# First blocks of a windowed attention: constant laid over masked scores by VectorE's predicated copy instead of mask matmuls

### What does this kernel compute?

```python
q_pos = starts[:, None] + jnp.arange(bs)[None, :]                    # bs = 128 queries a block
k_gpos = starts[:, None] + jnp.arange(L)[None, :] - (w - 1)          # w = 128
dist = q_pos[:, :, None] - k_gpos[:, None, :]
allowed = (dist > 0) & (dist <= w) & (k_gpos[:, None, :] >= 0)
scores = jnp.einsum('bhnqd,bhnkd->bhnqk', qb, kb) * scale
scores = jnp.where(allowed, scores, NEG)
attn = jax.nn.softmax(scores, axis=-1)
attn = jnp.where(allowed.any(-1)[None, None, :, :, None], attn, 0.0)
out = jnp.einsum('bhnqk,bhnkd->bhnqd', attn, vb)
```

### What does the change do?

The two mask matmuls of each block 0 go, and the scores start their accumulation themselves. VectorE now does a predicated copy for block 0 too, with a 0/1 mask of its own and, as data, one column of the constant broadcast over the block. Its semaphore counts every unit. In the setup two copies go and one memset comes.

```diff
-            ident_r = sb("ident_r", [P, P], f32r)
...
-            mask_first = sb("mask_first", [P, P], f32r)
+            mask_first, no_score = sb("mask_first", [P, P]), sb("no_score", [P, 1])
...
-            mask_f = spare[:, 2 * DA + D:2 * DA + D + P]
...
-                e.memset(mask_f, 0.0).then_inc(zeroed, 1)
+                e.memset(no_score[:, :], NEG)
+                e.memset(mask_first[:, :], 0.0).then_inc(zeroed, 1)
...
-                e.affine_select(out=mask_f, in_=mask_f, compare_op=ALU.is_ge, fill=NEG,
+                e.affine_select(out=mask_first[:, :], in_=mask_first[:, :], compare_op=ALU.is_ge, fill=1.0,
                                 base=0, pattern=[[-P - 1, P]], channel_multiplier=P)
...
-                e.tensor_copy(ident_r[:, :], ident[:, :])
-                e.tensor_copy(mask_first[:, :], mask_f)
...
-                    if b == 0:
-                        dve.wait_ge(score_full, UNITS * i + u + 1)
-                    else:
-                        dve.wait_ge(score_full, UNITS * i + u + 1)
-                        e.copy_predicated(out=own, mask=from_prev[:, :].bitcast(i32).unsqueeze(1).to_broadcast([P, HG, P]), data=prev
-                                          ).then_inc(score_merged, 1)
-                        dve.wait_ge(score_merged, MERGED * i + g * (T - 1) + b)
+                    dve.wait_ge(score_full, UNITS * i + u + 1)
+                    covered = from_prev if b > 0 else mask_first
+                    other = prev if b > 0 else no_score[:, :].unsqueeze(1).to_broadcast([P, HG, P])
+                    e.copy_predicated(out=own, mask=covered[:, :].bitcast(i32).unsqueeze(1).to_broadcast([P, HG, P]), data=other
+                                      ).then_inc(score_merged, 1)
+                    dve.wait_ge(score_merged, UNITS * i + u + 1)
                     e.tensor_reduce(row_max[:, g, :, b], own, AX.X, ALU.max).then_inc(score_free, 1)
...
-                    if b == 0:
-                        for par in range(2):
-                            own = SB[:, par, :].rearrange("p (t w) -> p t w", t=2)[:, :, P:WIN]
-                            e.matmul(own, ident_r[:, :], mask_first[:, :].unsqueeze(1).to_broadcast([P, 2, P]),
-                                     start=True, stop=False, skip_group_check=True)
...
                             op = e.matmul(SB[:, par, hh * WIN + lo:(hh + 1) * WIN], qS[rows, buf, tile, b * P:(b + 1) * P],
-                                          kS[rows, buf, tile, k0:k0 + w], start=(b > 0), stop=True, skip_group_check=True)
+                                          kS[rows, buf, tile, k0:k0 + w], start=True, stop=True, skip_group_check=True)
```

More of the change, by code:

```diff
@@ L398, in sandwich_kernel @@
             score_full, score_merged, score_free = sem("score_full"), sem("score_merged"), sem("score_free")
-            MERGED = G * (T - 1)
             keyed = Banks([[f"T{u}{hp}" for u in range(UNITS)] for hp in range(2)], [sem("keyed_full0"), sem("keyed_full1")],
```

### What does the profiler show before the change?

The page is one execution under the profiler, slowest core; times in us unless marked ns, Lnnn a source line. Parts: engine busy times, 40 slices in busy tenths (PEclk is TensorE's granted clock), DMA queues, the critical chain, the costliest instruction groups (busy, mean ns, idle before and its releaser), DMA issues.

```text
span 1935.0 us, 41720 instructions
## 1 busy us (share of the span) xinstructions
PE 1746.4 (90%) x12978; PEld 1429.0 (74%) x12979; DVE 1264.3 (65%) x3121; ACT 997.8 (52%) x2314; POOL 796.6 (41%) x970
## 2 busy tenths in 40 slices
PE   0699999999999999988899995999999999999994
PEld 0466666666666666655788895999999999978884
DVE  3477878888888887776667666533333333367884
ACT  0366766676667676666433333444444444434553
POOL 2045555455555554555368774000000000067773
PEclk9789989999999998898799997999999999999997
DMA  2555655655556665462265443222222222258874
GB/s 46 87 82 85 107 93 99 110 104 104 105 103 106 110 111 99 82 115 91 68 207 166 165 137 118 68 73 70 73 73 73 72 72 73 74 158 209 195 180 94
DMA packets 175902, 205.94 MB, mean 106 GB/s; under 512 B 28209, under 2 KB 142450, under 8 KB 175762
## 3 DMA queue, kind: packets, MB, share of 16 engines
q1 hardware_dynamic: 153874, 161.66, 38.1%
q0 software_dynamic: 20736, 41.96, 8.5%
q10 hardware_dynamic: 1152, 0.52, 0.2%
HBM read 84.34 MB, written 68.81 MB: 79 GB/s over the span
## 4 chain that ended last, share of the span: by engine, by line
PE 73%; DVE 8%; ACT 6%; issue 5%; POOL 4%; SPq 1%; DMA 1%; ACTq 1%; POOLq 0%; DVEq 0%
PE bank L485 5%; PE bank L487 5%; PE bank L486 5%; PE bank L2295 5%; PE bank L1530 5%; PE bank L2296 4%; PE bank L2297 4%; PE bank L1585 4%; PE bank L1550 4%; PE bank L1532 3%; PE bank L1531 3%; ACT prob L1026 3%; PE bank L2316 3%; PE bank L2318 3%; PE bank L2317 3%
## 5 line engine op out<-in xcount | busy, mean ns | idle before, releaser
L2438 POOL DMA_INDIRECT f_y<-yg_scratch,index_all x128 | 133.1, 1040 | 552.1 <-DMA yg_scratch<-b_y 513.4
L897 POOL TENSOR_SCALAR_AFFINE_SELECT prob<-prob 128x512 f32<-128x512 f32 x256 | 164.0, 641 | 396.3 <-ACT prob L1026 396.2
L1026 ACT ACTIVATE prob<-bank 128x512 f32<-128x512 f32 (+1 forms) x512 | 249.1, 539 | 117.0 <-PE bank L1572 114.4
L2186 DVE TENSOR_TENSOR b_h<-b_h,bank 128x352 f32<-128x352 f32 x136 | 70.9, 521 | 291.7 <-ACT b_h L2134 291.7
L1305 DVE COPY_PREDICATED bank<-from_prev,bank 128x512 f32<-128x512 int32 x192 | 133.0, 693 | 107.7 <-PE bank L1550 104.0
L1308 DVE TENSOR_REDUCE row_max<-bank 128x4 f32<-128x512 f32 x256 | 177.2, 692 | 28.3 <-PE bank L1550 20.9
L2295 PE MATMUL bank<-wgu_h,bxT_h 128*128 x544 | 180.5, 332 | 1.0 <-DVE bxT_l L2181 0.7
L2296 PE MATMUL bank<-wgu_l,bxT_h 128*128 x544 | 177.4, 326 | 0.0
L2297 PE MATMUL bank<-wgu_h,bxT_l 128*128 x544 | 176.5, 324 | 0.0
L2134 ACT ACTIVATE b_h<-bank 128x352 f32<-128x352 f32 x136 | 63.2, 465 | 211.2 <-PE bank L2297 211.2
L1585 PE MATMUL bank<-prob,v_sb 128*32 128x256 f32 (+1 forms) x2048 | 164.8, 377 | 0.5 <-ACT pvT L1033 0.5
(11 more groups left out here) (338 smaller groups left out, 5102.5 us busy)
## 6 DMA issues: line engine op xcount, KB each, us to landing
bx<-xg_scratch SPq DMA_DIRECT2D x136, 128.0 KB, 2.0
yg_scratch<-b_y SPq DMA_DIRECT2D x136, 128.0 KB, 1.7
kS<-qk_h SPq DMA_DIRECT2D x128, 128.0 KB, 3.9
qS<-qk_h SPq DMA_DIRECT2D x128, 128.0 KB, 5.9
x_in<-in_L_attn_x_dram SPq DMA_DIRECT2D x16, 512.0 KB, 5.1
kS<-qk_l SPq DMA_DIRECT2D x64, 128.0 KB, 4.8
qS<-qk_l SPq DMA_DIRECT2D x64, 128.0 KB, 6.7
x_res<-in_L_attn_x_dram SPq DMA_DIRECT2D x16, 512.0 KB, 4.0
```

The costliest lines, as they stand in the source:

```text
L897: op = e.affine_select(out=own, in_=own, compare_op=ALU.is_gt, fill=0.0, base=0, pattern=[[0, HG], [1, P]], channel_multiplier=-1)
L1026: e.activation(prob[:, u % SLOTS, 2 * hp:2 * hp + 2, 0:w], src[:, :, 0:w], ACT.Exp, scale=SCALE).then_inc(keyed.frees[hp], 1)
```

### How long did it take before?

| | |
|---|---|
| median of 3 runs | 1938.85 us (1935.59 to 1940.67) |
| the profiled execution's own time | 1936.79 us |
| its span in the profile | 1935.0 us |
| TensorE matmul (PE) busy | 1746.4 us, 90% |
| TensorE weight load (PEld) busy | 1429.0 us, 74% |
| VectorE (DVE) busy | 1264.3 us, 65% |
| ScalarE (ACT) busy | 997.8 us, 52% |
| GpSimd (POOL) busy | 796.6 us, 41% |
| share of PE in the chain of waits that ended last | 73% |
| share of DVE in that chain | 8% |

### Faster or slower?

The kernel now needs 0.75% more time.

| | before | after |
|---|---|---|
| median | 1939.71 us (10 runs) | 1953.63 us (1945.98 to 1964.35, 10 runs) |
| ratio after/before | | 1.0075, 95% interval 1.0052 to 1.0098 |
| profiled execution's own time | 1936.79 us | 1958.24 us |
| its span | 1935.0 us | 1956.5 us |
| its mean granted clock | 0.957 | 0.945 |

The kernel became slower by 0.75%, where 0.4% faster was forecast. First the page after: busy time and instructions of the engines, TensorE's granted clock in 40 slices, and the chain of waits by engine.

The account below looks back on a forecast made before the run. TensorE was taken to set the pace, with VectorE barely under it. 11.5 us saved from mask matmuls less 3 us for delays gave 8.5 us, so 1930.4 us, between 1920 and 1942 us.

Parts of the forecast that it names:

- TensorE sets the pace at 46.6 to 46.9 of 50 us, VectorE has room at 42.6: Where the change acts, at full clock: TensorE sets the pace; added copies bring VectorE to about 45.4 of 50 us.
- 15.4 us of matmuls removed, three pairs of four count, 11.5 us: 64 first blocks each lose a mask-matmul pair holding 0.24 us of the chain; pairs just ahead of TensorE waits give nothing.
- The copy of 0.70 us fits, since the next scores start 1.66 us later; 3 us for what is delayed: In first blocks, the copy before the bank-freeing maximum fits; later projection and key transfer take back 3 us over the program.
- The strongest way to the other side: VectorE's delays reach TensorE in 32 first blocks, 22.4 us against 15.4 saved: 1945.9 us; slower by over 0.3%, chance 0.18.
- The clock, put at nothing: For TensorE, the forecast used busy times at the full granted clock and had no term for a clock change.

### Why was the prediction wrong?

The main cause of the measured outcome is the granted clock of TensorE, which stood at half for longer with the change. At the full clock the changed kernel is the faster one: a sequence of attention takes 50.43 us instead of 50.71, about 4.5 us over 16. But it ran at a mean clock of 0.947 (median of 12 executions, 0.941 to 0.951), while the kernel before ran at 0.957 to 0.960. Time follows the clock within one kernel: the changed one took 1948.0 us at 0.951 and 1964.35 us at 0.942, and a fit through its executions gives some 15 us for 0.01. The traces give the same price: 0.01 of the mean clock is 39 us at half clock, and each us at half cost a sequence some 0.38 us, in the kernel before as in the changed one. The 0.010 of clock is so worth about 15 us; less 4.5 us that is 10 us, at the lower end of what was measured, 14 us with an interval of 10 to 19 us. In the two traces attention ended 14.7 us later (949.8 us against 935.1), with 143 us of it at half clock against 102. With the change in groups 2 and 3 alone the clock was 0.962 and the kernel took 1927.29 us; with it in groups 0 and 1 alone 0.9555 and 1950.45 us.

- **TensorE sets the pace at 46.6 to 46.9 of 50 us, VectorE has room at 42.6.** Right as an average, wrong as a ground for the rest. For 15 us of a sequence VectorE ran with one gap of 0.27 us already before (528 to 543 us), and TensorE waited for it by 0.87 and 0.43 us; the average hid that. This is the step that failed at the full clock.
- **15.4 us of matmuls removed, three pairs of four count, 11.5 us.** Too much. With the matmuls gone and nothing in their place a sequence was 0.51 us shorter, not 0.72: the two pairs outside VectorE's long stretch are worth their full 0.48 us (50.2 us with the change there alone), so the two at it, by the difference, nearly nothing.
- **The copy of 0.70 us fits, since the next scores start 1.66 us later; 3 us for what is delayed.** The copy takes 0.744 us. The next scores start 1.66 us after the maximum in group 2's first block, which was the unit read, and the copy fits in groups 2 and 3: with the change in groups 2 and 3 alone the copies cost nothing and the kernel took 1927.29 us, ratio 0.9928. In groups 0 and 1 the copy stands in VectorE's stretch without a gap, which is 21 us long after the change. With the change there alone a sequence was 0.22 us longer and the kernel took 1950.45 us, ratio 1.0063. Two things follow the copy there: the scores wait 1.24 and 1.08 us for their banks (0.87 and 0.43 before), and the gate products slide over a product of GpSimd and take 2.51 us instead of 1.86.
- **It is the place, not VectorE's load.** With as many copies of that length, but behind the maximum that frees the banks, into a tile in SBUF (and the masked part left uncovered), the kernel took 1923.94 us, ratio 0.9916. With the copies ahead of the maximum and the matmuls kept too it took 1941.94 us, ratio 1.0006: a sequence was 0.24 us longer, the clock 0.9605, and the time the same.
- **The strongest way to the other side: the copy reaches TensorE in half of the first blocks, 22.4 us of waits against 15.4 us saved.** The mechanism was right and its size close: the waits of scores on maxima grew by 24.1 us, from 30.6 to 54.7 us between 77 and 900 us of the traces, and in a full-clock sequence from 1.3 to 2.8 us, two copies' length. But other waits of TensorE shrank by 12.1 us (on GpSimd's mix from 15.5 to 5.9, on ScalarE's exponentials from 3.1 to 0.6), so by the waits alone the change would still have gained 3.4 us. It came out at 0.75% slower by a term that the prediction did not have, the granted clock.
- **The clock, put at nothing.** The prediction summed at the full clock, from stretches without a fall, and gave no reason why the clock should stay as it was. This is the step that turned a gain into a loss. In the trace of the changed kernel the clock fell to half eleven times between 75 and 860 us, before six times. From 280 us on nine of its eleven sequences have one, always 44 to 49 us behind ScalarE's copy of the pooled rows, which comes once in each, and there TensorE's longest waits of the sequence stand (1.24 and 1.08 us on the maxima, then 0.52 and 0.68 us, no single wait longer); falls in neighbouring sequences came 51.2 or 54.6 us apart. The two sequences without a fall had the same waits, so they alone do not decide. In the Trainium skill, TensorE: Matmul & The Clock Gate, What's actually happening, the gate follows how busy the array has been, and two levels are seen. The two levels agree with the traces (1.00 and 0.50), and so do falls at the place of the longest waits. That less standing in a sequence means a higher clock is not what the runs show: with two groups' matmuls put back into the changed kernel, TensorE idled 3.32 us of a sequence instead of 3.93 and the clock was 0.9415, at 1967.69 us.

What is shown: copies ahead of the maxima of groups 0 and 1 make a full-clock sequence longer, those of groups 2 and 3 do not; the change in the first two groups alone is slower, in the other two faster; and the loss over the full-clock sum goes with the clock. What stays open is why the clock fell more often, and with it the larger part of the loss: nearly the same waits (1.08, 1.08 and 0.52 us) went with a clock of 0.9605 where a sequence took 50.95 us and of 0.9415 where it took 50.48 us. The length alone was tried and is not the reason (50.44 us with the change in group 2 alone, clock 0.9595, 1935.36 us). That falls lock in, each one moving the next sequence to where it falls again, fits the spacing of 54.6 us in the kernel with the lowest clock, but is not shown: no run here forced such a state or broke it. Nor is it explained why the kernel with neither matmuls nor copies had a clock of 0.954 and the one with copies behind the maximum 0.962, with nearly the same waits.

### What carries over to other kernels?

Before work is moved from the engine that sets the pace to one that has room on average, look at the room in each place where the work will stand: the same edit was worth 0.72% in two groups of heads and cost 0.63% in the other two. Where the engine has no gap, even a short instruction is on the path if it stands ahead of the one that frees a buffer; behind it, it was free here. And where a loop's period is nearly the same each time, compare the granted clock over several executions before believing a difference of 1%: 0.01 of clock was 15 us here, more than all that the edit saved.

### What did the runs show of the hardware?

- The clock's falls in attention can be periodic. In the kernel with the lowest clock (all copies, and the mask matmuls of groups 0 and 1 put back) nine followed each other 54.6 us apart, each 10.2 us at half clock with TensorE busy for all of it, and each lengthened the sequence from 50.48 to about 54.6 us. No single wait of TensorE ahead of them was longer than 1.08 us.
- A predicated copy over 128x512 float32 in PSUM took 0.695 us with a PSUM tile as data and 0.744 us with one SBUF column broadcast (0.744 to 0.754 us by the kernel); it is recorded as a form of its own.
- Two VectorE products of 128x512 in SBUF took 1.86 us where a GpSimd product of 1.49 us overlapped their last 0.57 us, 2.51 us where one of 1.50 us lay wholly beside them, and 1.72 us in the kernel with the copies behind the maximum, where a product of 1.49 us overlapped their last 0.57 us too, so the overlap is not all that counts. The Trainium skill, GPSIMD Engine Reference, Specifications, has VectorE's instructions with two SBUF inputs contend with GpSimd for its SBUF interfaces; the trace agrees in the pair that lies wholly beside GpSimd's product.
